# Scatters of the second batch without a wait for TensorE, all ahead of the first results, and an earlier second product for two of the last pairs

### What does this kernel compute?

```
x = ln(x + attention0(x))        # 16 heads, scores to the 4th power, causal
x = ln(x + ffn0(x))              # 2 experts, one chosen per token
x = ln(x + attention1(x))        # 32 heads, softmax, causal
x = ln(x + ffn1(x))              # 32 experts, 6 chosen per token, and a shared expert

scores = sigmoid(x @ gate_w)                       # the last block, 2048 x 32
topk_w, topk_i = top_k(scores, 6);  topk_w /= sum(topk_w)
act    = silu(x @ wg[e]) * (x @ wu[e])             # 96 wide, for each chosen expert e
routed = sum over the 6 of topk_w * (act @ wd[e])
shared = silu(x @ sg) * (x @ su) @ sd              # 192 wide
out    = ln(x + routed + shared)
```

### Which lines change?

Three edits. A scatter of parts 1 and 2 no longer waits for `latest["PE"]`, only for its part's list. All scatters that are still in the list are called before the loop over pairs; the two in each turn of the loop are gone. And in the last turns of the loop `pair_down` is called one turn sooner, so that turn 62 has two of them (pairs 60 and 61) and turn 63 has pair 62; only pair 63 is left behind the loop.

```
--- before.py
+++ after.py
@@ -1787,7 +1787,7 @@
                 return dict(turn=[lambda take, give, t=t: turn(t, take, give) for t in range(t0, t0 + n, 2)], logits=logits, by_token=by_token,
                             score=score, scores=(shares, best, others), pick=pick, picks=(own, share, rows_of), rank=rank, counts=counts,
                             ranks=(tiles_of, bases, ranked), slots=slots, slot_parts=(places, slots_of), go_on=go_on, experts=experts,
-                            scatter_singly=[lambda i=i: scatter(i, 1, (latest["PE"],))
+                            scatter_singly=[lambda i=i: scatter(i, 1, () if part else (latest["PE"],))
                                             for i in range(t0 * TOP_K, (t0 + n) * TOP_K)])
 
             def bring_experts(n, free):
@@ -2004,6 +2004,7 @@
                         shared_add(steps[n - 1][0], start)
                     if n < len(steps):
                         shared_mult(*steps[n])
+                scatter_some(len(to_scatter))
 
                 xt_bank, xt_ring, gate_bank, hid_ring = Ring(2), Ring(3), Ring(2), Ring(2)
                 ht_bank, ht_ring, y_bank, y_ring = Ring(2), Ring(2), Ring(2), Ring(10)
@@ -2125,15 +2126,16 @@
                 turn_pair(1)
                 for p in range(PAIRS):
                     gates(p)
-                    scatter_some(2)
                     if p >= 1:
                         turn_pair_hidden(p - 1)
                     if p + 4 < PAIRS:
                         bring_pair(p + 4)
                     if p + 2 < PAIRS:
                         turn_pair(p + 2)
-                    if p >= 2:
+                    if 2 <= p < PAIRS - 1:
                         pair_down(p - 2)
+                    if p >= PAIRS - 2:
+                        pair_down(p - 1)
                     t, third = divmod(p - FIRST_PAIRS - 4, 3)
                     if 0 <= t < TILES - 2:
                         if third == 0:
@@ -2151,7 +2153,6 @@
                 for t in range(TILES - 2, TILES):
                     bring_back(t, landed_first)
                 turn_pair_hidden(PAIRS - 1)
-                pair_down(PAIRS - 2)
                 pair_down(PAIRS - 1)
 
                 all_in = (*last_landed.values(), (downed, ml, PAIRS - 1))
```

### What did one profiled run look like?

The page is one execution under the profiler, slowest core; times in us unless marked ns, Lnnn a source line. Parts: engine busy times, 40 slices in busy tenths (PEclk is TensorE's granted clock), DMA queues, the critical chain, the costliest instruction groups (busy, mean ns, idle before and its releaser), DMA issues.

```text
span 1550.9 us, 26467 instructions
## 1 busy us (share of the span) xinstructions
PE 1307.6 (84%) x9434; PEld 830.2 (54%) x9434; DVE 1040.1 (67%) x2748; ACT 878.3 (57%) x1244; POOL 681.5 (44%) x862
## 2 busy tenths in 40 slices
PE   6477756776789999689999898999999978799995
PEld 5233443333567877434444544444444445699984
DVE  7757697768443366868777576777988256355685
ACT  3578627877442343347777575666777641366660
POOL 8477254657201104213233742432237627666661
PEclk9599986998999999669899999989999979899998
DMA  2690000013302101000000000000004445577875
GB/s 94 227 362 15 1 1 1 1 48 99 102 11 72 42 14 43 0 1 1 2 1 1 1 1 1 2 1 1 1 18 162 166 183 175 184 212 213 264 258 224
DMA packets 69143, 124.40 MB, mean 80 GB/s; under 512 B 7318, under 2 KB 55190, under 8 KB 67992
## 3 DMA queue, kind: packets, MB, share of 16 engines
q1 hardware_dynamic: 56728, 85.99, 17.3%
q0 software_dynamic: 12288, 36.72, 6.3%
HBM read 60.29 MB, written 62.39 MB: 79 GB/s over the span
## 4 chain that ended last, share of the span: by engine, by line
PE 53%; DVE 24%; ACT 10%; POOL 6%; issue 4%; DMA 2%; SPq 0%; POOLq 0%; DVEq 0%; ACTq 0%
PE psum L2459 10%; PE psum L2345 8%; PE psum L2434 7%; PE psum L2665 6%; DVE psum L3057 5%; PE psum L2564 4%; DVE probs L3077 3%; PE psum L2688 3%; ACT probs L2790 3%; PE psum L2406 3%; PE psum L2585 3%; POOL many_x L3778 2%; PE psum L2448 2%; DVE neg_max L3060 2%; PE psum L362 2%
## 5 line engine op out<-in xcount | busy, mean ns | idle before, releaser
L2788 ACT ACTIVATE probs<-psum,exp_shift 128x1024 f32<-128x1024 f32 (+1 forms) x320 | 325.6, 1031 | 147.9 <-PE psum L2434 143.7
L3057 DVE CUSTOM_DVE_ANT_0 psum<-psum,stage 128x512 f32<-128x512 f32 (+3 forms) x512 | 288.6, 618 | 86.1 <-PE psum L2406 86.0
L3714 POOL TENSOR_SCALAR_AFFINE_SELECT probs<-probs 128x512 f32<-128x512 f32 x192 | 140.3, 742 | 369.9 <-ACT probs L2788 267.7
L2434 PE MATMUL psum<-qt,kt 32*128 32x512 f32 (+5 forms) x1152 | 240.3, 451 | 53.2 <-ACT probs L2790 19.8
L2406 PE MATMUL psum<-kt,qt 32*128 32x512 f32 (+3 forms) x768 | 208.5, 455 | 21.5 <-DVE neg_max L3057 15.1
L3077 DVE TENSOR_TENSOR probs<-probs 128x1024 f32<-128x1024 f32 (+1 forms) x136 | 169.6, 1291 | 63.0 <-ACT probs L2790 62.8
L2434 PEld LDWEIGHTS psum<-qt,kt 32*128 32x128 f32 (+1 forms) x1152 | 106.6, 198 | 194.6 <-issue 77.5
L2459 PE MATMUL psum<-probs,v 128*32 128x256 f32 (+3 forms) x2048 | 178.2, 447 | 1.9 <-POOL probs L3714 1.9
L3785 POOL DMA_INDIRECT results<-sp_y,sp_row x128 | 125.9, 984 | 60.1 <-ACT sp_y L2849 32.3
L2790 ACT ACTIVATE probs<-psum 128x1024 f32<-128x1024 f32 (+1 forms) x160 | 140.5, 947 | 7.4 <-PE psum L2434 7.4
L3060 DVE TENSOR_REDUCE neg_max<-psum 128x1 f32<-128x256 f32 (+3 forms) x256 | 111.1, 484 | 30.7 <-PE psum L2406 30.5
(11 more groups left out here) (362 smaller groups left out, 2585.4 us busy)
## 6 DMA issues: line engine op xcount, KB each, us to landing
many_x<-blank SPq DMA_DIRECT2D x2, 10240.0 KB, 50.6
sp_xs<-many_x SPq DMA_DIRECT2D x64, 320.0 KB, 3.9
sp_w<-in_sparse SPq DMA_DIRECT2D x8, 1280.0 KB, 10.0
x_turned<-results SPq DMA_DIRECT2D x8, 768.0 KB, 7.2
sp_back<-results SPq DMA_DIRECT2D x8, 768.0 KB, 10.6
sorted_x<-blank SPq DMA_DIRECT2D x2, 1152.0 KB, 6.5
sorted_y<-y SPq DMA_DIRECT2D x18, 128.0 KB, 1.7
rows<-in_x SPq DMA_DIRECT2D x4, 512.0 KB, 7.1
```

Source lines behind the costliest of these rows:

```text
L2434: inst = pe.matmul(psum[:, base - early:base + QCH - q0], A.kt[rows, k_slot, key * P:(key + 1) * P], A.qt[rows, q_slot, c * QCH + q0 - ear ...
L2788: inst = act.activation(dst, view, ACT.Exp, bias=exp_shift[:, 0:1])
L3057: inst = dve.tensor_tensor_reduce(src, src, causal_bf[:, (4 - cols) * P:4 * P], -1.0, -MASKED, ALU.add, ALU.min, dst)
L3714: pool.affine_select(out=dst, in_=dst, compare_op=ALU.is_ge, fill=0.0, base=0, pattern=[[0, 4], [1, P]], channel_multiplier=-1).then_inc(p ...
```

### How fast was the old version?

| what | value |
|---|---|
| three runs, us | 1553.4, 1554.28, 1550.3 |
| profiled execution, us | 1552.69 |
| its span from the first to the last instruction, us | 1550.9 |
| mean granted clock of PE, of full speed | 0.911 |
| busy: PE, DVE, ACT, POOL, us | 1307.6, 1040.1, 878.3, 681.5 |
| POOL's scatters, line L3778 | 96 of 968 ns in the mean, 92.9 us |
| POOL's results, line L3785 | 128 of 984 ns in the mean, 125.9 us |
| share of the chain that ended last: PE, DVE, ACT, POOL | 53%, 24%, 10%, 6% |

### What did the forecast say?

POOL's late scatters were taken to set PE's hole before pair 8, costing 14.1 us. 1552.69 less 12.7 and 0 gave 1540.0; with the median 0.7 above the profiled run, 1540.5 was forecast, range 1536.5 to 1546.5.

### Faster or slower?

Change in run time: -0.54%.

The changed kernel took 1545.01 us (median of 22 runs, 1537.54 to 1551.66), the kernel before 1553.17 beside it on the same chip (22 runs, 1545.9 to 1560.36). By the medians it is 8.2 us faster. The ratio is 0.9946, 95% interval [0.993, 0.9962], which is a gain of 5.9 to 10.9 us. The forecast was 1540.5, a gain of 12.9. The direction was right and the time lies in the range, but a third of the forecast gain is missing.

What follows compares the result with a forecast made beforehand.

Steps and rivals of the forecast that it cites:

- The last scatter 9.7 us sooner: POOL's second batch: 48 scatters in one row at 1.27 us steps, the last starting at 1324.3 against 1334.02.
- The second list: POOL's 25th scatter would start at 1295.1; the second half's list, there at 1291.44, would cause no new wait.
- DVE and POOL: Rival: DVE's scalings and copies block POOL's scatters for 2.8 us; gain 9.9, time 1543.3; chance 0.06.
- POOL waiting for room: Rival: full DMA engines make each scatter await the previous landing, steps of 2.6 us; time about 1605; chance 0.03.
- I count the three slow turns as gone: PE behind pair 8: clock stays up in the smaller hole, so the 3.0 us lost at clock 0.50 vanish.
- the first rival: PE around pair 8: clock falls all the same or pairs 9 to 11 load late; gain 9.7, time 1543.5; chance 0.08.
- part one: Scatters without waits for PE and ahead of results: pair 11 starts 12.7 us sooner, bounds 14.1 and 5.0 or 3.0 less.
- Landing and load take as long as before: Last scatter to pair 8's transposes: unchanged duration, so these start 9.7 us sooner, at 1329.8.
- Part two at 0, ends -1.0 to +1.0: Loop's end, second products one pair sooner: no net effect, between a gain of 1.0 and a loss of 1.0.
- The good end: Loop's end: gain of 1.0 if POOL's long DMA at 1508.67 meets other DVE work and takes 0.96, not 1.96.
- y of pair 62 is ready by 1513.2: Loop's end: pair 62's scaled results are ready before POOL takes the first at 1513.64.
- POOL idle among the last six results: Loop's end: named sign that the forecast is wrong, with POOL waiting there for ACT.

Runs made afterwards that it cites:

- hole filled, all: Early scatters without the tail edit, plus 16 idle products on PE ahead of the wait for pair 8; 1544.03 us, 0.9954 to the kernel before.
- turn later: Early scatters without the tail edit, with pair 8's transposes one turn later on PE; 1544.27 us, 0.9934 to the kernel before.
- adds later: The changed kernel with DVE's adds of tile 5 and the loads behind them moved after the last second product; 1539.27 us, 0.9925 to the kernel before.
- load alone: Early scatters without the tail edit, with SP bringing pair 9 only when pair 8 has landed; 1542.65 us, 0.9951 to the kernel before.

### Why was the prediction right, and where it was not?

- **The last scatter 9.7 us sooner: right.** It came 9.3 us sooner (72.56 - 63.22). The first of the row came 2.6 us sooner rather than 3.0; the step is the 1.27 us that was taken from the earlier trace rows. The second list did not hold POOL up, and the first result stands where it was said to.
- **DVE and POOL: the rival is out.** The longest scatter of the profiled change is 1.04 us. The scatter that starts inside the scaling at 1261.79 took 0.99. The blocking of which the Trainium skill speaks (SBUF — State Buffer, Who interferes with whom) does not show in any of the 48.
- **POOL waiting for room: out.** It would have decided from a step of 1.48 us on; the step is 1.27. From 1262 to 1266, with the DMA engines full (share 1.04), scatters went on at that pace:

```profile
1262.00:1266.00 4.00, 1.40 (x12) 0.92 (x16) 1.17 (x4) 1.31 (x3) 2.98 (x4) 1.00 1.04 429
```

- **"I count the three slow turns as gone": this step failed.** The row from 1290 to 1294 had shown PE busy for less than half of the time at a clock of 1.00, and I took a short hole for harmless. The turn behind pair 8 cost 1.9 us too much (4.73 against 2.82). The clock fell in the changed kernel both times. Of the eleven executions with the early scatters it fell in eight, behind holes of 1.86 to 4.13 us; in the three where it stayed the holes were 0.39 ("hole filled, all"), 1.46 ("turn later") and 1.92 us ("adds later"). That the hole brings the fall about is therefore likely but not shown. Nor is all of the 1.9 us the clock: at the full clock the turn behind the hole still takes 3.38 and 3.39 us ("hole filled, all", "adds later"), 0.56 more than 2.82, with 0.24 to 0.26 us of it idle ahead of pair 7's first product. By these two executions some 1.35 us are the clock, and 0.56 are lost behind the hole at the full clock too. For the same reason the 3.0 us of slow turns before the change, which I had put down to the clock alone, were not shown to be that. The low clock was the first rival, which I had given 0.08 together with late loads; with these 1.9 us it is the largest term that is missing from part one.
- **"Landing and load take as long as before": mis-sized.** 5.5 us were taken; the eleven executions with early scatters show 5.7 to 7.8, in the profiled one of the change 6.42, 0.9 too much. Either the landing takes 3.5 to 4.8 us instead of 2.5, or the load up to 3.9 instead of 2.97. Loads of later pairs are not the cause ("load alone"). What it is stays open; holding POOL's results back until the landing was not tried.
- **The sum of part one.** 9.55 gained by A; 12.7 less 0.4 for the late last scatter, 0.9 for the arrival and 1.9 for the slow turn is 9.5.
- **Part two at 0, ends -1.0 to +1.0: this step failed too.** It costs 2.1 us in one execution, beyond the end, and 0.8 in the other; the tail's edit alone costs 1.6. The good end happened: the DMA of 1.96 us at 1508.67 is 0.96 now. It belongs to the order and not to chance: that DMA (the second result of pair 60) took 1.95 to 1.97 us in all nine executions with the old end of the loop and 0.96 in all five with the new one. So the new order saves 1.0 us here, and what it costs is that much more than the difference in B. But "y of pair 62 is ready by 1513.2" missed two terms. The second product of pair 61 takes 1.13 us where I counted 0.87, the distance to a product that starts before this one has ended, and 0.65 us of reading the expert numbers comes behind it, which had cost no idle time before. And the clock may fall behind the 1.14 us wait, which went with 1.4 us more. The sign that I had named for it, POOL idle among the last six results and waiting for ACT, is there.
- **The time.** 9.6 less 0.8 to 2.1 is 7.5 to 8.8, and the medians say 8.2. The time lies in the range because its high end had been drawn to take in the smaller gains of the rivals; 1545.0 is nearer to the time of the first rival (1543.5) than to the forecast, and two losses that the sum had at nothing came together.

### What carries over to other kernels?

A hole that shrinks is not a hole that is gone: do not count back the whole of what the clock lost behind it, and ask of each wait that a new order adds what small costs (a register read, the fill of a product) it lays bare. Before a long saving is credited to an edit, compare two executions at a point ahead of the edit; here half of the difference of two spans had arisen there.

### What did the runs show that I had not expected?

Nearly the whole spread between executions lies ahead of the change: S ran from 1253.74 to 1268.94 us over the fourteen profiled executions, while S to the end stayed within 0.3 us for the same kernel run twice (279.8 and 279.5) and within 0.9 for the other (282.1 and 281.2).

Some of POOL's DMAs do get longer, though not beside what I had feared. From S on, in the fourteen executions, each scatter or result that took more than 1.04 us, up to 1.97, ran beside an operation of DVE with two inputs in SBUF (TENSOR_TENSOR), most often an addition of returned rows; those beside copies and scalings alone took 1.04 at most. Many beside such an operation took 0.96 all the same, and no run tried whether it is the cause.

Whether the clock falls is not told by the length of the hole alone. In the profiled execution of the change PE stood still for 2.73 us at 1282.27 and the clock of that stretch was 1.00; the hole of 2.21 us before pair 8 was followed by 0.50:

```profile
1285.00 1.99 PE L2608 MATMUL psum<-shared_down,s_hid 128*128 128x256 f32 x8 [2.73 <-DVE s_hid L3402]
```

```profile
1282.27:1285.00 2.73, 0.00 (x0) 0.00 (x1) 2.52 (x11) 0.00 (x0) 2.09 (x3) 1.00 0.92 356
```

```profile
1286.00:1287.20 1.20, 1.10 (x7) 0.65 (x5) 0.90 (x5) 0.00 (x0) 0.90 (x2) 1.00 0.39 145
```

The last row shows that it stayed at 1.00 behind that hole as well. What tells the two holes apart is open.
